# Second stage of a GNN layer: block 2 in two column halves, the last 32 rows behind block 0, epsilon inside the statistics

**Trace summary.** How to read it: one execution, slowest core, us unless ns; L and a number is a source line. 1 busy time by engine, 2 the same in 40 slices (tenths; PEclk the granted TensorE clock), 3 DMA queues, 4 the chain that set the end, 5 groups by cost and what they waited for, 6 DMA issues and landing times.

```text
span 85.7 us, 1630 instructions; the slowest of 8 cores (83.7 to 85.7 us)
## 1 busy us (share of the span) xinstructions
PE 72.9 (85%) x416; PEld 37.2 (43%) x416; DVE 62.7 (73%) x115; ACT 60.8 (71%) x84; POOL 45.3 (53%) x103
## 2 busy tenths in 40 slices
PE   1998889854999999999999999999999999993100
PEld 0332434421455555555555555555555544442100
DVE  3065997899997979999899999735860095588650
ACT  1523586499999999999999959899935299333300
POOL 4625583745823232689798988889920000432510
PEclk9999999998589999999999999999999999999975
DMA  0988999999999999999999600000000000003061
GB/s 3 248 157 236 300 307 306 314 348 342 341 340 328 316 332 325 346 324 332 330 325 161 112 1 0 0 0 4 4 8 8 0 8 0 0 0 122 16 231 47
DMA packets 5717, 14.83 MB, mean 173 GB/s; under 512 B 708, under 2 KB 1860, under 8 KB 5572
## 3 DMA queue, kind: packets, MB, share of 16 engines
q1 hardware_dynamic: 5556, 14.44, 54.9%
q10 hardware_dynamic: 144, 0.21, 0.8%
HBM read 13.80 MB, written 0.85 MB: 171 GB/s over the span
## 4 chain that ended last, share of the span: by engine, by line
PE 65%; DMA 13%; SPq 6%; ACT 4%; DVE 4%; issue 3%; POOL 1%; DVEq 0%; ACTq 0%; POOLq 0%
PE psum L520 19%; PE psum L521 19%; PE psum L524 18%; DMA adjT<-adjT_own 13%; PE psum L560 3%; PE psum L556 3%; PE psum L555 3%; SPq L233 3%; SPq L237 2%; ACT psum L343 2%; ACT h_hi L355 1%; SPq L229 1%; ACT psum L393 1%; DVE bn L490 1%; DVE x_own L474 1%
## 5 line engine op out<-in xcount | busy, mean ns | idle before, releaser
L520 PE MATMUL psum<-a_hi,h_hi 128*128 128x416 f16 x104 | 36.3, 349 | 2.2 <-ACT h_hi L355 1.5
L521 PE MATMUL psum<-a_lo,h_hi 128*128 128x416 f16 x104 | 36.3, 349 | 0.0
L524 PE MATMUL psum<-a_hi,h_lo 128*128 128x416 f16 x104 | 20.7, 339 | 1.3 <-DVE h_lo L432 1.3
L277 POOL TENSOR_SCALAR var_eps<-mv 128x2 f32<-128x2 f32 (+1 forms) x18 | 5.8, 321 | 27.7 <-DVE mv L405 13.6
L399 DVE BATCH_NORM_STATS2 bn<-x 128x6 f32<-128x512 f32 x26 | 16.8, 683 | 4.3 <-DMA x<-x_own 3.9
L343 ACT ACTIVATE psum<-x,nmr,rstd 128x512 f32<-128x512 f32 x25 | 18.5, 770 | 1.4 <-DVE h_lo L432 0.9
L412 DVE SCALAR_TENSOR_TENSOR a_lo<-adjT,a_hi 128x832 f16<-128x832 f32 (+1 forms) x15 | 16.3, 1089 | 2.1 <-ACT a_hi L364 2.0
L432 DVE TENSOR_TENSOR h_lo<-psum,h_hi 128x1024 f16<-128x1024 f32 (+1 forms) x14 | 15.5, 1111 | 2.5 <-ACT h_hi L355 2.5
L520 PEld LDWEIGHTS psum<-a_hi,h_hi 128*128 128x128 f16 x104 | 10.4, 100 | 12.1 <-issue 4.5
L364 ACT ACTIVATE a_hi<-adjT 128x832 f16<-128x832 f32 (+1 forms) x15 | 11.9, 796 | 3.8 <-DMA adjT<-adjT_own 3.8
L524 PEld LDWEIGHTS psum<-a_hi,h_lo 128*128 128x128 f16 x104 | 10.0, 98 | 10.0 <-issue 2.4
(11 more groups left out here) (56 smaller groups left out, 53.6 us busy)
## 6 DMA issues: line engine op xcount, KB each, us to landing
x<-x_own SPq DMA_DIRECT2D x11, 512.0 KB, 15.8
adjT<-adjT_own SPq DMA_DIRECT2D x11, 416.0 KB, 17.5
w_raw<-w SPq DMA_DIRECT2D x1, 1024.0 KB, 19.3
x<-x_own SPq DMA_DIRECT2D x3, 256.0 KB, 6.2
out<-rows_out SPq DMA_DIRECT2D x3, 256.0 KB, 2.6
adjT<-adjT_own SPq DMA_DIRECT2D x3, 208.0 KB, 7.5
x<-x_own SPq DMA_DIRECT2D x2, 128.0 KB, 3.2
bias<-b SPq DMA_DIRECT2D x1, 256.0 KB, 19.8
```

The source lines that it names most:

```text
L520: nc.tensor.matmul(g_acc[c], hi, a_hi[:, t % RING, :], start=(t == 0), stop=False)
L521: nc.tensor.matmul(g_acc[c], hi, a_lo[:, t % RING, :], start=False, stop=False)
L524: return nc.tensor.matmul(g_acc[c], h_lo[:, t % RING, c * P:(c + 1) * P], a_hi[:, t % RING, :], start=False, stop=(t == T - 1))
```

**Starting point.**

- time, median of 3 runs: 87.87 us (86.8 to 87.92)
- profiled execution: its time: 86.87 us
- profiled execution: span of the slowest core: 85.7 us
- spans of the 8 cores: 83.7 to 85.7 us
- PE busy: 72.9 us (85%)
- VectorE (DVE) busy: 62.7 us (73%)
- ScalarE (ACT) busy: 60.8 us (71%)
- GpSimd (POOL) busy: 45.3 us (53%)

**Reference program.**

```python
def _layernorm(x, axis=-1, eps=1e-05):
    m = jnp.mean(x, axis=axis, keepdims=True)
    v = jnp.var(x, axis=axis, keepdims=True)
    return (x - m) / jnp.sqrt(v + eps)
...
    h = jnp.maximum(_layernorm(x, axis=-1), 0.0)
    x = x + _L0_gnn_ref(h, adj, weight, bias)      # x + adj @ (h @ weight) + bias
    h = jnp.maximum(_layernorm(x, axis=-1), 0.0)
    x = x + _L1_gnn_ref(h, adj, rel_pair_index, Wq, bq, Wk, bk)
    return x
```

**Patch.** Block 2's product is computed in two column halves in two banks, and VectorE and ScalarE work on it by halves. The last 32 rows follow block 0 on TensorE and VectorE; the joining matmul stands within block 1's products. The statistics of a block get an extra group of three values, with no elements and with 512 times epsilon as its sum of squares, so that the variance comes with epsilon added; GpSimd then makes `rstd` in one step and `nmr` in one more (four steps before). `h2` is in SBUF, no longer in PSUM. Half of block 2 is stored by ScalarE's queue. `STORE_COUNTS` are the waits' counts for this. Long removed pieces are cut by `...`; they stand in the kernel above.

```diff
-        own["h2_acc"] = [psum[:, bank, :] for bank in (2, 3, C)]
+        own["products"] = [[(slice(0, D), psum[:, C, :])], [(slice(0, D), psum[:, C + 1, :])],
+                           [(slice(0, HALF), psum[:, C + 2, 0:HALF]), (slice(HALF, D), psum[:, C + 3, 0:HALF])]]
...
-        last_product = psum[:, C + LAST, 0:PART_COLS]
-        spread_acc = psum[:, 1, 0:PARTS * 6]
...
-        flag_acc = psum[0:1, 0, 0:1]
-        h2_acc = own["h2_acc"]
+        products = own["products"]
+        last_product = psum[:, 0, 0:PART_COLS]
+        spread_acc = psum[:, 1, 0:PARTS * 6 + 3]
+        flag_acc = psum[0:1, 2, 0:1]
...
+        def store_block(engine, b, cols, after):
+            first, rows = BLOCKS[b]
+            engine.wait_ge(rows_made[b], after)
+            engine.dma_start(dram["out"][first:first + rows, cols], rows_out[0:rows, b, cols]).then_inc(stored[b], 16)
         def sync_stores(sp):
-            for b, (first, rows) in enumerate(BLOCKS[:-1]):
-                sp.wait_ge(rows_made[b], 1)
-                sp.dma_start(dram["out"][first:first + rows, :], rows_out[0:rows, b, :]).then_inc(stored[b], 16)
-            first, rows = BLOCKS[-1]
+            store_block(sp, 0, slice(0, D), 1)
+            first, rows = BLOCKS[LAST]
             sp.wait_ge(rows_made[LAST], 1)
             sp.dma_start(dram["out"][first:first + rows, :].rearrange("r (q j) -> q r j", q=PARTS), rows_last[:]
                          ).then_inc(stored[LAST], 16)
+            store_block(sp, 1, slice(0, D), 1)
+            store_block(sp, 2, HALF_COLS[0], 1)
...
         def pool_rows(pool):
-            for b in range(LAST):
...
+            def block_scale(b):
+                of = slice(T + b, T + b + 1)
+                pool.wait_ge(block_var[b], 1)
+                nc.gpsimd.tensor_tensor(rstd[:, of], mv[:, T + b, 1:2], minus_half[:, 0:1], ALU.pow).then_inc(block_rstd[b], 1)
+            def block_bias(b):
+                of = slice(T + b, T + b + 1)
+                pool.wait_ge(block_rstd[b], 1)
+                nc.gpsimd.tensor_scalar(nmr[:, of], mv[:, T + b, 0:1], rstd[:, of], -1.0, ALU.mult, ALU.mult
+                                        ).then_inc(block_nmr[b], 1)
+            block_scale(0)
+            block_bias(0)
+            block_scale(LAST)
+            for b in range(1, LAST):
+                block_scale(b)
+                block_bias(b)
...
-                act.wait_ge(stat_done, len(STEPS) + b + 1)
-                nc.scalar.activation(h2_acc[b], x1[:, b, :], ACT.Relu, bias=nmr[:, T + b:T + b + 1],
-                                     scale=rstd[:, T + b:T + b + 1]).then_inc(h2_made, 1)
+            def rectified(b):
+                act.wait_ge(block_nmr[b], 1)
+                for cols, _ in products[b]:
+                    nc.scalar.activation(h2[:, b, cols], x1[:, b, cols], ACT.Relu, bias=nmr[:, T + b:T + b + 1],
+                                         scale=rstd[:, T + b:T + b + 1]).then_inc(h2_made[b], 1)
+            count_ones(act, LATE_COUNTS[0])
+            rectified(0)
+            rectified(1)
+            rectified(2)
+            store_block(act, 2, HALF_COLS[1], 2)
...
+            nc.vector.memset(own_part[:], 0.0)
+            nc.vector.memset(spread_parts[:, PARTS * 6:PARTS * 6 + 2], 0.0)
+            nc.vector.memset(spread_parts[:, PARTS * 6 + 2:], EPS * D / PARTS)
+            nc.vector.memset(block_spread[:], 0.0).then_inc(part_zeroed, 1)
             dve.wait_ge(part_zeroed, 1)
+            for b in range(LAST):
+                at = 6 * len(products[b]) + 2
+                nc.vector.memset(block_spread[:, b, at:at + 1], EPS * D)
             for q in range(PARTS):
                 ins = nc.vector.memset(own_part[part(q)[0], q, :], 1.0)
-            ins.then_inc(own_part_made, 1)
+            ins.then_inc(parts_set, 1)
...
-            def add_product(b):
...
+            def block_variance(b):
+                n = 6 * len(products[b]) + 3
+                nc.vector.bn_aggr(mv[:, T + b, :], block_spread[:, b, 0:n]).then_inc(block_var[b], 1)
+            def add_product(b, half=0):
+                cols, product = products[b][half]
+                dve.wait_ge(product_done[b], half + 1)
+                linked(nc.vector.scalar_tensor_tensor(out=x1[:, b, cols], in0=product, scalar=1.0 / PRODUCT_SCALE,
+                                                      in1=x1[:, b, cols], op0=ALU.mult, op1=ALU.add))
+            def x1_spread(b, half=0):
+                return nc.vector.bn_stats(block_spread[:, b, 6 * half:6 * half + 6], x1[:, b, products[b][half][0]])
+            def add_rows(b, half=0):
+                cols, _ = products[b][half]
+                dve.wait_ge(h2_made[b], half + 1)
+                nc.vector.tensor_tensor(rows_out[:, b, cols], h2[:, b, cols], x1[:, b, cols], ALU.add
+                                        ).then_inc(rows_made[b], 1)
             for c in range(C):
                 dve.wait_ge(g_hi_made, c + 1)
                 nc.vector.scalar_tensor_tensor(out=g_lo[:, c, :], in0=g_acc[c], scalar=G_SCALE / (ADJ_SCALE * H_SCALE),
                                                in1=g_hi[:, c, :], op0=ALU.mult,
                                                op1=ALU.subtract).then_inc(g_lo_made, 1)
-            dve.wait_ge(bias_added, len(BLOCKS))
...
+            dve.wait_ge(parts_set, 1)
+            dve.wait_ge(bias_added, LAST)
+            add_product(0)
+            linked(x1_spread(0))
+            block_variance(0)
+            dve.wait_ge(last_bias_added, 1)
+            dve.wait_ge(product_done[LAST], 1)
+            linked(nc.vector.scalar_tensor_tensor(out=x1_last[:], in0=last_product, scalar=1.0 / PRODUCT_SCALE,
                                                   in1=x1_last[:], op0=ALU.mult, op1=ALU.add))
             linked(nc.vector.bn_stats(spread_last[:], x1_last[:]))
-            dve.wait_ge(own_part_made, 1)
-            nc.vector.tensor_tensor(spread_parts[:], spread_last[:].rearrange("p (a n) -> p a n", a=1).broadcast_to(
-                [P, PARTS, 6]), own_part[:], ALU.mult).then_inc(parts_spread, 1)
-            add_rows(1)
+            nc.vector.tensor_tensor(spread_parts[:, 0:PARTS * 6].rearrange("p (q n) -> p q n", n=6),
+                                    spread_last[:].rearrange("p (a n) -> p a n", a=1).broadcast_to([P, PARTS, 6]),
+                                    own_part[:], ALU.mult).then_inc(parts_spread, 1)
             dve.wait_ge(parts_joined, 1)
-            nc.vector.bn_aggr(mv[:, T + LAST, :], spread_acc).then_inc(var_done, 1)
-            add_rows(2)
+            nc.vector.bn_aggr(mv[:, T + LAST, :], spread_acc).then_inc(block_var[LAST], 1)
+            add_rows(0)
+            add_product(1)
+            linked(x1_spread(1))
+            block_variance(1)
             s = T + LAST
-            dve.wait_ge(rstd_done, len(STEPS) + len(BLOCKS))
+            dve.wait_ge(block_rstd[LAST], 1)
             linked(nc.vector.tensor_scalar(h2_last[:], x1_last[:], mv[:, s, 0:1], rstd[:, s:s + 1], ALU.subtract,
                                            ALU.mult))
             nc.vector.scalar_tensor_tensor(out=rows_last[:], in0=h2_last[:], scalar=0.0, in1=x1_last[:],
                                            op0=ALU.max, op1=ALU.add).then_inc(rows_made[LAST], 1)
+            add_product(2, 0)
+            x1_spread(2, 0)
+            add_rows(1)
+            add_product(2, 1)
+            linked(x1_spread(2, 1))
+            block_variance(2)
+            dve.wait_ge(act_counted, len(CHUNKS))
+            nc.vector.tensor_reduce(ones_of_row[:], ones_seen[:], AX.X, ALU.add).then_inc(ones_summed, 1)
+            add_rows(2, 0)
+            add_rows(2, 1)
...
+        def pe_rows(pe):
+            def high(b, half, k):
+                first, rows = BLOCKS[b]
+                cols, product = products[b][half]
+                hi = g_hi[:, k, first:first + rows]
+                nc.tensor.matmul(product, hi, w_hi[:, k, cols], start=(k == 0), stop=False)
+                nc.tensor.matmul(product, hi, w_lo[:, k, cols], start=False, stop=False)
+            def low(b, half, k):
+                first, rows = BLOCKS[b]
+                cols, product = products[b][half]
+                return nc.tensor.matmul(product, g_lo[:, k, first:first + rows], w_hi[:, k, cols], start=False,
+                                        stop=(k == C - 1))
             pe.wait_ge(w_lo_made, C)
-            def times_weight(b):
...
+            for k in range(C):
+                pe.wait_ge(g_hi_made, k + 1)
+                high(0, 0, k)
+            for k in range(C):
+                pe.wait_ge(g_lo_made, k + 1)
+                mm = low(0, 0, k)
+            mm.then_inc(product_done[0], 1)
             first, rows = BLOCKS[LAST]
             for k in range(C):
                 for g, w in ((g_hi, w_hi), (g_hi, w_lo), (g_lo, w_hi)):
@@ -571,20 +632,34 @@
```

(84 more changed lines are left out.)

1 line of the change is left out of this document (removed).

**Predicted.** Bound: a chain of PE's products, block 2's VectorE, GpSimd, ScalarE, VectorE steps, last rows and store. A later second half, shortened by halves, with the store unchanged, gave +2.3 us: 90.2 or 89.2, taken as 89.7 us, range 88.2 to 91.0.

**Effect.** New time over old: 1.0167, so slower.

| | before | after |
|---|---|---|
| time, median of 20 runs | 87.44 us | 88.20 us |
| ratio, 95% interval | | 1.0167 (1.0140 to 1.0194) |
| profiled execution: its time | 86.87 us | 88.56 us |
| its span, slowest core | 85.7 us | 87.3 us |
| spans of the 8 cores | 83.7 to 85.7 us | 85.6 to 87.3 us |

The ratio leaves out executions that a slower state disturbed, so it isn't the ratio of the two medians. The change made the kernel slower by 1.7%: 0.0167 x 87.44 us = 1.46 us.

A forecast was written before the change was run, and what follows sets the result against it.

The forecast's parts named there:

- The delay of block 2's second half: VectorE stands in block 1's row addition for h2 until near 80.4 us; the second half's sum starts at 81.2.
- TensorE's part: Block 1's product moves from 74.3 to about 76.7 us, block 2's second half from 76.9 to about 79.2.
- The gain of the halves: Block 2's final sum to last row addition: 3.6 us instead of 4.9, by half-width VectorE work and two fewer GpSimd steps.
- The store behind it: From the last row addition to the end of the span: 3.1 us, staying as in the kernel before.
- The sum: Last row addition ends at 84.9 us against 82.6 for the last rows before, store unchanged: +2.3 us.
- the place as the loss: PE runs the last rows (0.8 us) before block 1, then stands for VectorE's block 0 and last-row statistics.

The follow-up runs named there:

- the flag later: The changed kernel with block 1's rows added behind block 2's statistics, plus a useless 512-column VectorE addition ahead of the flag: 88.13 us, 1.0176 of the kernel before.
- the whole-block kernel: The changed kernel with block 2 in one piece and block 1's rows added behind its statistics: 85.83 us, 0.9912 of the kernel before.

**Why the prediction was right in direction and too large.**

The main cause of the slowdown is where block 1's row addition stands in VectorE's queue, once block 2 is split and the last rows are in their new place: between the two halves. VectorE takes the second half only after it has stood for block 1's `h2` and added block 1's rows. With that one line moved behind block 2's statistics, block 2's variance was ready 1.32 us sooner (9.54 us after the start of block 0's sum instead of 10.86). Taking either the split or the new place back ends the slowdown. With block 2 in one piece and block 1's rows added behind its statistics, VectorE's last result came at 11.96 us instead of 13.72, and the kernel took 0.9912 (0.9865 to 0.9958) of the time before instead of 1.0167 (1.0140 to 1.0194). With the halves kept and the last rows put back behind block 2, it took 0.9913 (0.9863 to 0.9962). Both keep epsilon in the statistics and `h2` in SBUF. Without these two, in the kernel before, the last rows moved alone took 1.0149 (1.0061 to 1.0236), but there four of eight cores had a few packets of the last store about 2 us late; the other four ended some 0.6 us after the kernel before.

That moving the line alone makes the kernel faster isn't shown by a time: in that run (1.0273 of the time before) seven of eight cores had such late packets. Its one core without them ended at 14.68 us, against 15.63 in the changed kernel.

- **The delay of block 2's second half** was forecast: its sum was to start 9.4 us after block 0's (81.2 - 71.8), because VectorE stands for block 1's `h2`. It started at 9.20 us. With the one line of block 1's row addition moved behind block 2's statistics, it started at 7.89 us, and VectorE was done 0.95 us sooner. TensorE's part was forecast too (block 1's product about 2.4 us later; its sum came 2.07 us later), but it isn't what bound the end: TensorE had the second half's product ready at 7.17 us (78.81 - 71.64), 2.03 us before its sum. With the joining matmul moved behind block 1's products, block 1's sum started 1.18 us sooner, and the kernel still took 1.0199 (1.0114 to 1.0284) of the time before. In that run VectorE stood 1.47 us for the last rows' `rstd`, so it doesn't show what the join costs.
- **The gain of the halves failed.** The step "from block 2's sum to the last row 3.6 us instead of 4.9" was the largest credit of the sum. It measured 4.52 us with the halves and 4.70 us with block 2 whole (11.96 - 7.26): the halves bring 0.2 us there, and against that stands the first half's work ahead of the second sum. Of the missing 0.9 us, 0.39 is the gap behind the second sum (0.49 us, 0.10 is usual). Two of the gains did come: without the gap the way from the sum to the variance is 1.27 us instead of 1.77, and with GpSimd's fewer steps the way from the variance to `nmr` is 1.14 us instead of 1.47. That makes 4.90 - 0.50 - 0.33 = 4.07 us, and for the forecast 3.6 ScalarE's pass and the row additions by halves had to bring some 0.5 us more. They brought nothing: from `nmr` to the end of the last addition it took 1.72 us by halves, 1.70 us with block 2 whole and 1.66 us in the kernel before. ScalarE's two halves took 1.09 us instead of 0.81, the two additions 0.92 us instead of 0.69, which eats what their overlap brings.
- **The store behind it was mis-sized the other way.** It was taken over from the kernel before as 3.1 us and measured 1.9 us. Before, the 64 KB store of the last rows was issued 0.7 us behind a 256 KB store, on the same queue. After, the stores at the end are the two halves of block 2, 128 KB each, on two queues, and the last rows are long out. That this is why it is shorter fits the runs, but no run changed the stores alone. In the changed kernel with the last rows put back behind block 2 it was 2.7 us.
- **The sum.** 2.90 us more on VectorE and 1.2 us less in the store make 1.67 us by the traces, 1.46 us by the ratio; +2.3 us was forecast. Against the forecast VectorE was done 0.6 us later (0.2 us sooner at the start of the second sum, 0.9 us more behind it) and the store took 1.2 us less, which leaves the 0.6 us between +2.3 and +1.67. That two errors of 0.9 and 1.2 us point opposite ways is luck, and without it the time would not have come as near. (The prediction's 81.2 + 3.6 is 84.8, where it says 84.9.) The measured 88.20 us lies at the low edge of the range of 88.2 to 91.0, and the change is within 2%, where slower by over 2% had the highest chance.
- **What the prediction didn't see** is that the new place of the last rows also helps the end: it takes VectorE's last rows and their store out of the tail. The kernel with block 2 in one piece ends a core at 14.07 to 14.32 us with its last result at 11.96; the kernel before at a median of 13.96 with its last result at 10.82. Of VectorE's 1.14 us more, the shorter store gives all but 0.3 us back. That its time is 0.9% below the kernel before, and not 0.3% above it, isn't explained by these marks: its cores spread less (83.8 to 84.7 us in its profile, against 83.7 to 85.7), and the time is that of the slowest; why they do is open. The prediction booked the place as the loss and the halves as a gain of over 1 us. The halves' own balance is 0.05 us of cost: 0.12 us more of VectorE's work ahead of the variance, 0.07 us less behind it.

**What to carry to other kernels.**

A split of the last piece can pay only if the queue is free when the second part is ready. It also has to bring more than the halves cost: here two halves of an addition took 0.92 us and the whole 0.69. Lay the in-order queue of the busiest engine out with its waits, and put an operation that waits for another engine behind those that the final chain needs, not between them. Price the end of a kernel by which store comes last, its size and what is ahead of it on its queue, and not by the number of the kernel before. Where cores end in two groups 2 us apart, look at each core before taking the time as the verdict on an edit.

**What the runs showed of the hardware.**

- **A gap at a fixed place of VectorE's stream.** In the changed kernel and five variants of it with different orders a gap of 0.33 to 0.49 us lay between the 21st and the 22nd VectorE instruction of the second stage, whatever they were: ahead of the second half's statistics in the changed kernel (0.49), ahead of the variance with block 1's addition moved (0.49), ahead of block 1's addition with block 2 whole (0.33). In the kernel before VectorE waits for ScalarE's `h2` there and starts 0.10 us behind it (81.08, 81.18), and with only the last rows moved the 22nd instruction follows at once; neither has the set-up instructions that the change added. It fits a boundary in the fetching of instructions: in all 48 cores of the six kernels with the gap, a packet of the instruction queue q14 comes 0.4 to 1.2 us behind it, and in the two kernels without it only 11.5 us or more after the start of block 0's sum, when VectorE's last row results are made. No run here proves it. The Trainium skill, page "Runtime: NRT & Kernel Launch", section "Instruction fetch mechanics", has instructions come in blocks of 16 KiB and calls the cost of crossing one "mostly hidden". The trace agrees with a fixed place in the stream; if the gap is such a crossing, 0.39 us of it show where it meets the final chain, as here.
- **VectorE's row additions hold GpSimd up once `h2` is in SBUF.** GpSimd's `rstd` took 0.55 us alone, but 0.93 us (block 1's addition moved), 0.99 us (join moved) and 0.87 us (last rows put back) where it was issued beside an addition of two SBUF operands. In the kernel before, with `h2` in PSUM, it took 0.55 us though the addition ran beside it (81.21 beside 81.18). It also depends on which starts first: where `rstd` had started 0.15 us or more ahead of the addition, it took 0.56 us (75.43 and 75.58 in the changed kernel) and 0.55 us (79.57 and 79.82 with block 2 whole). The Trainium skill, "GPSIMD Engine Reference", section 1 "Specifications", has GpSimd's SBUF interfaces shared with VectorE, with contention where a VectorE instruction has two SBUF inputs; these rows agree.
- **`h2` in SBUF isn't faster for ScalarE:** 0.81 us for 512 columns, 0.78 us into PSUM.
- **One sixteenth of the last store 2 us late.** It struck four of eight cores with the last rows moved alone, seven with block 1's addition moved, six with the flag later, and none in the profiles of the whole-block kernel, of the last rows put back, of the join moved and of the changed kernel. These kernels' VectorE times don't differ between late and other cores. In 14 of the 17 late cores, and in 2 of the other 7 of those kernels, an instruction packet moved within the same 0.25 us as packets of that store. What sets it is open.
